# A fused decoder layer on one core: new hand-written engine orders for its first block

## The chip, the core and the metric

The kernel runs on one core of one Trainium2 chip. The time is the device time of one launch in microseconds (us); three launches of the kernel before gave 1197.27, 1198.33 and 1199.56 us.

## The reference

Four sequences of 512 rows, 512 wide. Each goes through attention, a selective state space model that reads a context tensor, and a feed-forward network, each added to the running rows:

```python
x = x + attn(layernorm(x))            # 16 heads of 32, causal mask and ALiBi bias, softmax
x = x + xattn(ctx, layernorm(x))      # conv of 4 taps, softplus dt, scan over time with 16 states, gate silu(z)
x = x + ffn(layernorm(x))             # 512 -> 1408 -> 512, weights as whole numbers, less 128, times a scale
# inside xattn, for each time step:
state = state * exp(d[..., None] * A) + (d * u)[..., None] * b[:, None, :]
y = einsum('bdn,bn->bd', state, c)
```

## The kernel before

The program has two blocks, and the second starts when every engine has left the first. The first (`mixers`) does attention and the state space model for all four sequences; the second (`feed_forward`) does the feed-forward network. Only the first is touched.

In the first block each engine works through a list of named steps in the order in which they are written, and an instruction that waits holds up everything behind it on its engine. The lists are three tables of text: `OPENING` (line 116) prepares sequence 0, `CYCLE` (line 138) finishes sequence b and prepares sequence b+1 (names with a `+`), once for b = 0, 1 and 2, and `CLOSING` (line 189) finishes sequence 3. `whole_plan` (line 242) strings them together, one list for each of the engines PE (TensorE), DVE (VectorE), ACT (ScalarE) and POOL (GpSimd) and one for SP, which issues every DMA. The waits are in the code of the steps and not in the tables, so a table decides only what stands behind what. PSUM banks of the projections are handed out in the order in which TensorE's list names them.

The steps that matter here, with the number of their pair, group or state n, and a half hf of a state:

- Attention. `score.p` makes the scores of pair p (32 pairs in a sequence) in PSUM; `max.p` (L903, DVE) finds the row maxima; `exps.p` (L1119, ACT) makes the probabilities; `turn.p` (L726, PE) transposes them; `turned.p` (L1129, ACT) empties PSUM; `weigh.p` (L741, PE) multiplies by v. `den.g`, `den_out.g`, `rec.g` and `scale.g` (L845, DVE) divide a group of heads by its sums, `pv_out.g` brings the group's result to SBUF, `wo.t.k` (L603) projects it and `add_wo.t` (L851, DVE) adds it to the rows.
- State space. `xin`, `tap`, `conv`, `tanh` and `u` make the convolution; `xdbl`, `dt`, `dt_out` (L1095, L1096), `exp` (L1101), `ln` (L1105), `near`, `mask` (L885), `less`, `more`, `sum` (L891) and `du` (L895) make dt and du. For state n: `product.n` (L1236, POOL) is du times a row of B, `decay.n.hf` (L1141, ACT) is exp(dt A), `scan.n.hf` (L912, DVE) is the recurrence over time, `turn_state.n.hf` (L757, PE) transposes half of the states into PSUM and `add_state.n.hf` (L925, for n = 0 L921, DVE) adds them times C.
- Projections `q`, `k`, `v` (L603, PE) follow `stats1`, `var1`, `rstd1`, `rows1` (layer norm) and `xnT`, `xnT_out` (transposed rows). `split_hi.g` and `split_lo.g` (L834) cut q and k in two parts, and `stack0.g` and `stack1.g` (SP) move them into place. `load_b.n` (SP) brings the row of B that `product.n` reads.

The waits that tie the state chain together:

```python
def product(G):                                   # POOL
    if n == 0:
        dt_done.wait(pool, "du", b, KC - 1)
    pool.wait_ge(b_loaded[G % BRING], 16 * (G // BRING + 1))
    if G >= SRING:                                # SRING = 2 buffers of states
        pool.wait_ge(st_filled, TT * (G - SRING + 1))
def state(b, n, hf):                              # PE, turn_state
    if hf == 0:
        pe.wait_ge(scan_done, 2 * (G + 1))
    for t in range(2 * hf, 2 * hf + 2):
        if TT * G + t >= 2:
            pe.wait_ge(y_added, TT * G + t - 1)   # two PSUM banks
```

So `product.n` may start once `turn_state.(n-2).1` is done, and `turn_state.n.1` once half of `add_state.n.0` is done.

## Time and profile before

| | us |
|---|---|
| median of three runs | 1198.33 |
| the profiled execution's own time | 1200.13 |
| its span, first to last instruction | 1197.8 |
| first block (to 925 us) | 925 |
| second block | 272.8 |

The profile is of one execution. Times in it count from its first instruction. Busy time of PE is that of matmuls whose ends are modelled; idle time is put down to what ended it. The first block is four stages in a row: the opening to 93.5 us, three turns of the cycle, and the closing to 925 us.

### The profile page before, as it was taken

Reading aid. Unit: us, or ns where it says so; the run is one execution under the profiler, and the core shown is the slowest. Engines: PE = TensorE matmul, PEld = TensorE weight load, DVE = VectorE, ACT = ScalarE, POOL = GpSimd, SP = SyncE. Lnnn points to the kernel's source line nnn. Section 1 sums busy time; section 2 is a strip of 40 time slices with the busy share of each in tenths; the row PEclk is TensorE's granted clock in tenths of the full one; section 3 lists DMA queues with packets and bytes.
Section 4 is the critical chain, followed back from the end, with each engine's and each line's share of the span. In section 5 each row is a group of like instructions: output and inputs, shape, how many; then the busy total and the mean of one; then the engine's idle time right before and its main releaser. Section 6 shows DMA issues by size and latency. Waiting matters only on the chain. (4 is left out here: it accounts for less than half of the span.)

```text
span 1197.8 us, 16090 instructions
## 1 busy us (share of the span) xinstructions
PE 1034.0 (86%) x5753; PEld 702.4 (59%) x5753; DVE 969.2 (81%) x1163; ACT 629.1 (53%) x1295; POOL 411.5 (34%) x143
## 2 busy tenths in 40 slices
PE   5499988589998868999885899887795999999997
PEld 1247565445666554556664455666644777878785
DVE  3698798889899888888988889888877976565645
ACT  2637578544677863566777446777637421111110
POOL 0554243544343444633434544155643000000000
PEclk9699999899999978999997899999887999999999
DMA  6023133101723310164230114447302102020100
GB/s 225 27 70 108 44 81 81 53 10 48 208 72 81 82 40 23 44 166 118 71 77 14 62 45 134 124 116 228 124 1 70 72 1 106 1 105 0 59 12 36
DMA packets 39182, 90.96 MB, mean 76 GB/s; under 512 B 7049, under 2 KB 7325, under 8 KB 36290
## 3 DMA queue, kind: packets, MB, share of 16 engines
q1 hardware_dynamic: 39106, 89.97, 25.1%
q8 instruction: 45, 0.74, 0.3%
q14 instruction: 31, 0.25, 0.1%
HBM read 56.26 MB, written 8.59 MB: 54 GB/s over the span
## 5 line engine op out<-in xcount | busy, mean ns | idle before, releaser
L1236 POOL TENSOR_TENSOR S<-du,Bbc 128x2048 f32<-128x2048 f32 x64 | 319.5, 4994 | 452.3 <-PE ps L757 398.5
L912 DVE TENSOR_TENSOR_SCAN S<-dA,S 128x1024 f32<-128x1024 f32 x128 | 321.4, 2529 | 5.3 <-POOL S L1236 5.0
L1141 ACT ACTIVATE dA<-dt,A_c 128x511 f32<-128x511 f32 x256 | 166.7, 714 | 50.2 <-DVE dt L891 43.4
L757 PE MATMUL ps<-ident,S 128*128 128x128 f32 x1024 | 150.1, 290 | 47.9 <-DVE yT L925 35.7
L925 DVE SCALAR_TENSOR_TENSOR yT<-ps,CT,yT 128x512 f32<-128x512 f32 x240 | 168.3, 741 | 28.5 <-PE ps L757 27.8
L757 PEld LDWEIGHTS ps<-ident,S 128*128 128x128 f32 x1024 | 121.5, 148 | 88.7 <-issue 49.3
L1119 ACT ACTIVATE probs<-ps,nmax 128x128 f32<-128x128 f32 (+3 forms) x256 | 132.0, 525 | 50.8 <-DVE nmax L903 50.3
L1400 PE MATMUL ps<-xhi,whi 128*128 128x512 f32 x352 | 139.6, 397 | 0.0
L1400 PE MATMUL ps<-xlo,whi 128*128 128x512 f32 x352 | 139.3, 396 | 0.0
L903 DVE TENSOR_REDUCE nmax<-ps 128x2 f32<-128x256 f32 (+3 forms) x128 | 102.2, 815 | 38.0 <-PE ps L717 37.5
L1590 ACT ACTIVATE fa<-ps,sg_c 128x512 f32<-128x512 f32 x44 | 30.4, 690 | 191.1 <-PE ps L1400 191.1
L1129 ACT ACTIVATE PT<-ps 128x256 f32<-128x256 f32 (+3 forms) x128 | 89.0, 706 | 75.3 <-PE ps L726 50.7
L603 PE MATMUL ps<-wvo,xnT 128*128 128x512 f32 x256 | 123.0, 619 | 0.0
L726 PE MATMUL ps<-ident,probs 128*128 128x128 f32 x640 | 101.2, 299 | 23.1 <-ACT probs L1119 22.4
L726 PEld LDWEIGHTS ps<-ident,probs 128*128 128x128 f32 x640 | 79.3, 153 | 55.0 <-ACT probs L1119 39.0
L741 PE MATMUL ps<-PT,v 128*32 128x128 f32 x1280 | 92.9, 289 | 7.4 <-ACT xnT L1192 6.3
L741 PEld LDWEIGHTS ps<-PT,v 128*32 128x32 f32 x1280 | 64.4, 114 | 30.8 <-issue 21.0
L603 PEld LDWEIGHTS ps<-wvo,xnT 128*128 128x128 f32 x256 | 47.2, 197 | 58.3 <-issue 57.0
L1509 DVE SCALAR_TENSOR_TENSOR fa<-fa,ps 128x512 f32<-128x512 f32 x44 | 30.2, 686 | 61.1 <-ACT fa L1590 61.0
L715 PE MATMUL ps<-heads 98*128 98x128 f32 (+2 forms) x192 | 69.5, 384 | 10.8 <-ACT PT L1129 10.5
L1400 PEld LDWEIGHTS ps<-xhi,whi 128*128 128x128 f32 x352 | 66.3, 188 | 16.8 <-DVE xlo L1501 0.8
L1400 PEld LDWEIGHTS ps<-xlo,whi 128*128 128x128 f32 x352 | 66.3, 188 | 15.8
(127 smaller groups left out, 1623.3 us busy)
## 6 DMA issues: line engine op xcount, KB each, us to landing
heads<-parts SPq DMA_DIRECT2D x192, 128.0 KB
Bbc<-b_rows SPq DMA_DIRECT2D x64, 256.0 KB, 3.4
weights<-in_ffn_w SPq DMA_DIRECT2D x11, 768.0 KB, 5.5
rows<-in_x SPq DMA_DIRECT2D x4, 1024.0 KB, 5.5
wvo<-in_WvT SPq DMA_DIRECT2D x4, 1024.0 KB, 5.1
residual<-in_x SPq DMA_DIRECT2D x4, 1024.0 KB, 5.7
wvo<-in_WoT SPq DMA_DIRECT2D x4, 1024.0 KB, 7.0
x_dram<-residual SPq DMA_DIRECT2D x4, 1024.0 KB, 4.8
```

The costliest lines, as they stand in the source:

```text
L603: mm = pe.matmul(ring.bank(job)[0:rows, :], lhsT, rhs, start=(i == 0), stop=(i == count - 1))
L726: mm = pe.transpose(cut(ps[:, 2 * (p % 2) + a, :], jk), cut(probs[:, p % 2, a, :], jk), ident[:])
L741: mm = pe.matmul(pv[r, i * P:(i + 1) * P], v[:, jk, g * P + HD * hh:g * P + HD * hh + HD], cut(PT[:, p % 2, a, :], jk), start=(jk == 0), s ...
L757: mm = pe.transpose(cut(ps[:, 6 + t % 2, :], c), cut(S[:, G % SRING, c, :], t), ident[:])
L903: dve.tensor_reduce(nmax[:, p % 2, :], ps[:, 2 * (p % 2):2 * (p % 2) + 2, 0:cols], AX.X, ALU.max, negate=True).then_inc(maxed.sem, 1)
L912: dve.tensor_tensor_scan(flat(S[:, G % SRING, c, :]), flat(dA[:, G % 2, c, :]), flat(S[:, G % SRING, c, :]), 0.0, ALU.mult, ALU.add).then_ ...
L925: dve.scalar_tensor_tensor(out=yT[:, t, :], in0=ps[:, 6 + t % 2, :], scalar=CT[b % 2][:, t, n:n + 1], in1=yT[:, t, :], op0=ALU.mult, op1=A ...
L1119: ins = act.activation(probs[:, p % 2, a, 0:cols], ps[:, 2 * (p % 2) + a, 0:cols], ACT.Exp, bias=nmax[:, p % 2, a:a + 1], accum_out=den[:, ...
L1129: act.activation(PT[:, p % 2, :, 0:cols], ps[:, 2 * (p % 2):2 * (p % 2) + 2, 0:cols], ACT.Copy).then_inc(pt_emptied.sem, 1)
L1141: ins = act.activation(dA[:, G % 2, c, 1:], dt[b % 2][:, c, 1:], ACT.Exp, scale=A_c[:, c, n:n + 1])
L1236: pool.tensor_tensor(S[:, G % SRING, :, :], du[b % 2][:], Bbc[:, G % BRING, :].unsqueeze(1).broadcast_to([P, KC, SEQ]), ALU.mult).then_inc ...
L1400: mm = pe.matmul(o, r(a), r(b), start=(first and i == 0), stop=(last and i == len(terms) - 1))
```

## The change

The three tables are written anew. No step is added or removed: on every engine each table holds the same steps as before, in another order. In `OPENING` 55 of TensorE's 58 steps, 45 of DVE's 51, 35 of ACT's 44 and 12 of POOL's 13 keep their order among themselves; SP's list is the same. In `CYCLE` it is 154 of 233, 124 of 171 and 106 of 154 on TensorE, DVE and ACT, all of POOL's 26, and 21 of SP's 31; in `CLOSING` 103 of 175, 85 of 125, 83 of 125, 22 of 25 and 18 of 30. The new orders come from a longer search over a replay of the lists, which took the mean over durations shifted a little at random. Of the diff, the lines that are spoken of below:

```diff
 OPENING = {
     "PE": """
...
-        xnT.1.0 xnT.2.0 xnT.3.0 q.0.0 q.0.1 q.0.2 q.0.3 k.0.0 k.0.1 k.0.2 k.0.3 q.1.0 q.1.1 q.1.2 q.1.3 k.1.0 k.1.1 k.1.2 k.1.3 turn_state.0.0
-        turn_state.0.1 v.0.0 v.0.1 v.0.2 turn_state.1.0 turn_state.1.1 v.0.3 v.1.0 v.1.1 v.1.2 v.1.3 v.2.0 v.2.1 v.2.2 v.2.3 v.3.0 v.3.1 v.3.2 v.3.3
+        xnT.1.0 xnT.2.0 xnT.3.0 q.0.0 q.0.1 q.0.2 q.0.3 k.0.0 k.0.1 k.0.2 k.0.3 q.1.0 q.1.1 q.1.2 q.1.3 k.1.0 k.1.1 k.1.2 turn_state.0.0 k.1.3 v.0.0
+        turn_state.0.1 v.0.1 v.0.2 v.0.3 turn_state.1.0 turn_state.1.1 v.1.0 v.1.1 v.1.2 v.1.3 v.2.0 v.2.1 v.2.2 v.2.3 v.3.0 v.3.1 v.3.2 v.3.3
...
     "DVE": """
-        conv.0.1 conv.0.2 conv.1.1 conv_end.0 conv.1.2 conv.2.1 conv_end.1 conv.2.2 u.0 conv.3.1 conv.3.2 conv_end.2 conv_end.3 u.1 u.2 u.3 CT_out.0
-        stats1.0 stats1.1 near.0 near.1 stats1.2 stats1.3 var1.0 near.2 near.3 mask.0 mask.1 mask.2 mask.3 sum.0 sum.1 sum.2 sum.3 du.0 du.1 du.2 du.3
+        conv.0.1 stats1.0 conv.0.2 conv.1.1 conv_end.0 conv.1.2 conv.2.1 u.0 conv_end.1 conv.2.2 conv.3.1 conv.3.2 conv_end.2 conv_end.3 stats1.1 u.1
+        u.2 u.3 CT_out.0 stats1.2 stats1.3 var1.0 near.0 near.1 near.2 near.3 mask.0 sum.0 mask.1 mask.2 mask.3 sum.1 sum.2 sum.3 du.0 du.1 du.2 du.3
...
     "ACT": """
-        tap.0 tap.1 tap.2 tanh.0 tap.3 tanh.1 tanh.2 tanh.3 xdbl_out.0 dt_out.0 dt_out.1 exp.0 exp.1 dt_out.2 dt_out.3 exp.2 exp.3 ln.0 rows1.0
-        rows1.1 rows1.2 rows1.3 xnT_out.0 xnT_out.1 xnT_out.2 decay.0.0 decay.0.1 decay.1.0 xnT_out.3 q_out.0 k_out.0 split_hi.0 decay.1.1 decay.2.0
+        tap.0 tap.1 tap.2 tanh.0 tap.3 tanh.1 tanh.2 tanh.3 xdbl_out.0 dt_out.0 dt_out.1 dt_out.2 dt_out.3 exp.0 exp.1 exp.2 exp.3 ln.0 rows1.0
+        rows1.1 rows1.2 rows1.3 xnT_out.0 xnT_out.1 xnT_out.2 xnT_out.3 q_out.0 k_out.0 q_out.1 split_hi.0 decay.0.0 decay.0.1 decay.1.0 decay.1.1
...
     "POOL": """
-        rstd1.0 less.0 less.1 less.2 less.3 more.0 more.1 more.2 more.3 product.0 product.1 product.2 product.3""",
+        rstd1.0 less.0 more.0 less.1 less.2 less.3 more.1 more.2 more.3 product.0 product.1 product.2 product.3""",
...
 CYCLE = {
     "PE": """
-        score.0 score.1 q.2.0 q.2.1 q.2.2 turn_state.2.1 turn.0 q.2.3 turn.1 score.2 turn_state.3.0 score.3 k.2.0 k.2.1 turn.2 weigh.0 k.2.2 k.2.3
-        score.4 weigh.1 weigh.2 turn.3 turn.4 turn_state.3.1 q.3.0 q.3.1 score.5 score.6 weigh.3 weigh.4 q.3.2 turn_state.4.0 q.3.3 turn.5 turn.6
+        score.0 score.1 q.2.0 q.2.1 q.2.2 q.2.3 turn.0 turn_state.2.1 k.2.0 score.2 turn.1 turn_state.3.0 k.2.1 score.3 weigh.0 weigh.1 turn.2 k.2.2
+        k.2.3 turn.3 score.4 turn_state.3.1 q.3.0 turn.4 weigh.2 weigh.3 weigh.4 score.5 score.6 turn_state.4.0 q.3.1 q.3.2 turn_state.4.1 turn.5
...
     "DVE": """
-        max.0 max.1 scan.3.1 add_state.2.1 max.2 max.3 scan.4.0 max.4 add_state.3.0 split_lo.1 scan.4.1 add_state.3.1 max.5 max.6 add_state.4.0
-        scan.5.0 max.7 add_state.4.1 max.8 recip.0 scan.5.1 scan.6.0 max.9 scale.0 scan.6.1 max.10 conv+.0.1 add_state.5.0 conv+.0.2 add_state.5.1
+        max.0 max.1 scan.3.1 add_state.2.1 max.2 add_state.3.0 max.3 split_lo.1 scan.4.0 max.4 scan.4.1 add_state.3.1 max.5 max.6 add_state.4.0
+        scan.5.0 max.7 add_state.4.1 max.8 recip.0 scan.5.1 scan.6.0 scan.6.1 max.9 scale.0 add_state.5.0 max.10 add_state.5.1 max.11 add_state.6.0
...
-        add_state.9.1 max.22 max.23 CT_out+.0 add_state.10.0 scan.11.0 recip.2 max.24 max.25 add_state.10.1 scan.11.1 scan.12.0 near+.0 scan.12.1
-        near+.1 near+.2 near+.3 add_state.11.0 mask+.0 mask+.1 max.26 max.27 add_state.11.1 scan.13.0 mask+.2 add_state.12.0 max.28 max.29 mask+.3
-        scan.13.1 add_state.12.1 add_state.13.0 max.30 max.31 stats1+.0 stats1+.1 stats1+.2 stats1+.3 var1+.0 scan.14.0 scale.2 recip.3 add_state.13.1
-        scan.14.1 add_state.14.0 scale.3 add_wo.0 sum+.0 sum+.1 scan.15.0 sum+.2 sum+.3 du+.0 du+.1 du+.2 du+.3 scan.15.1 add_state.14.1
-        add_state.15.0 add_wo.1 stats2.0 scan+.0.0 scan+.0.1 add_state.15.1 add_wo.2 stats2.1 stats2.2 add_wo.3 stats2.3 var2.0 skip.0 add_state+.0.0
+        scan.10.1 add_state.9.1 max.22 max.23 add_state.10.0 CT_out+.0 scan.11.0 scan.11.1 recip.2 max.24 max.25 add_state.10.1 near+.0 scan.12.0
+        scan.12.1 near+.1 near+.2 near+.3 add_state.11.0 mask+.0 mask+.1 add_state.11.1 max.26 max.27 mask+.2 mask+.3 scale.2 max.28 add_state.12.0
+        max.29 scan.13.0 scan.13.1 max.30 max.31 stats1+.0 stats1+.1 stats1+.2 stats1+.3 recip.3 add_state.12.1 add_state.13.0 var1+.0 scan.14.0
+        scale.3 scan.14.1 add_wo.0 stats2.0 add_state.13.1 add_state.14.0 sum+.0 sum+.1 du+.0 du+.1 scan.15.0 sum+.2 sum+.3 du+.2 du+.3 scan.15.1
+        add_wo.1 add_wo.2 add_state.14.1 add_state.15.0 scan+.0.0 scan+.0.1 add_wo.3 stats2.1 add_state.15.1 stats2.2 stats2.3 skip.0 var2.0 scan+.1.0
...
     "SP": """
...
-        stack1.3 store_b+.0 load_b.14 load_b.15 load_x+.0 load_b+.0 load_b+.1 load_b+.2 load_b+.3 load_wv+.0 stack1+.0 stack0+.0 store_x2.0 load_b+.4
-        load_b+.5 load_res+.0""",
...
+        load_b.14 stack1.3 store_b+.0 load_x+.0 load_b.15 load_b+.0 load_wv+.0 load_b+.1 load_b+.2 load_b+.3 stack1+.0 load_b+.4 load_b+.5 stack0+.0
+        store_x2.0 load_res+.0""",
...
 CLOSING = {
     "PE": """
-        turn_state.2.1 score.0 q.2.0 q.2.1 score.1 q.2.2 q.2.3 turn.0 turn.1 score.2 score.3 weigh.0 turn_state.3.0 weigh.1 turn.2 turn.3 score.4
+        score.0 q.2.0 q.2.1 q.2.2 score.1 turn_state.2.1 turn.0 q.2.3 turn.1 score.2 score.3 weigh.0 turn_state.3.0 k.2.0 k.2.1 turn.2 turn_state.3.1
...
     "DVE": """
-        max.0 add_state.2.1 max.1 scan.3.1 max.2 max.3 scan.4.0 max.4 split_lo.1 add_state.3.0 add_state.3.1 max.5 max.6 scan.4.1 max.7 max.8 scan.5.0
+        max.0 max.1 scan.3.1 add_state.2.1 max.2 max.3 add_state.3.0 add_state.3.1 max.4 max.5 scan.4.0 scan.4.1 scan.5.0 split_lo.1 max.6 max.7
```

## Rows read from the trace of the kernel before

**Rows 1.** Busy time by stage: stretch, its us, then each engine's busy us.

```profile
core 0: us, PE busy (x) PEld busy (x) DVE busy (x) ACT busy (x) POOL busy (x), PEclk, DMA share, GB/s
0.00:93.50 93.50, 62.46 (x167) 28.95 (x167) 61.97 (x71) 41.32 (x61) 33.31 (x18) 0.84 0.35 109
...
312.70:526.90 214.20, 187.91 (x1159) 121.98 (x1158) 192.80 (x216) 137.38 (x289) 97.38 (x28) 0.94 0.28 77
...
743.10:925.00 181.90, 146.15 (x988) 102.33 (x986) 151.97 (x165) 121.63 (x301) 87.05 (x38) 0.91 0.37 116
925.00:1197.80 272.80, 258.34 (x1121) 205.84 (x1121) 176.31 (x282) 54.59 (x71) 3.02 (x3) 0.99 0.12 44
```

**Rows 2.** Waits of DVE in the cycle's second turn, 312.7 to 526.9: us, times, longest.

```profile
DVE nmax L903 <- PE ps L717: 7.9, 8, 2.1
DVE yT L925 <- PE ps L757: 6.1, 6, 1.9
```

**Rows 3.** Timeline of ACT in the opening: start, us, instruction, idle time before it.

```profile
31.73 1.16 ACT L1101 ACTIVATE du<-du 128x512 f32<-128x512 f32 x2
...
34.63 0.69 ACT L1095 ACTIVATE du<-ps,dtb_c 128x512 f32<-128x512 f32 x1 [0.44 <-PE ps L603]
...
54.06 3.78 ACT L1141 ACTIVATE dA<-dt,A_c 128x511 f32<-128x511 f32 x6 [6.28 <-DVE dt L891]
57.74 0.57 ACT L1029 ACTIVATE xnT<-ps 128x512 f32<-128x512 f32 x1
```

**Rows 4.** Timeline of PE in the opening.

```profile
58.37 2.08 PE L603 MATMUL ps<-xnT,WqT 128*128 128x512 f32 x2 [8.66 <-ACT xnT L1029]
60.24 5.73 PE L603 MATMUL ps<-xnT,WkT 128*128 128x512 f32 x8
65.81 3.60 PE L603 MATMUL ps<-xnT,WqT 128*128 128x512 f32 x8
...
72.67 1.04 PE L757 MATMUL ps<-ident,S 128*128 128x128 f32 x8
```

**Rows 5.** Timeline of DVE in the opening.

```profile
53.95 2.48 DVE L895 TENSOR_TENSOR du<-dt,u 128x512 f32<-128x512 f32 x4
61.05 10.94 DVE L912 TENSOR_TENSOR_SCAN S<-dA,S 128x1024 f32<-128x1024 f32 x3 [4.62 <-POOL S L1236]
...
74.64 2.28 DVE L912 TENSOR_TENSOR_SCAN S<-dA,S 128x1024 f32<-128x1024 f32 x1
```

**Rows 6.** Timeline of DVE at the handover in the cycle's second turn.

```profile
413.89 0.42 DVE L903 TENSOR_REDUCE nmax<-ps 128x2 f32<-128x256 f32 x1 [2.14 <-PE ps L717]
...
449.58 1.41 DVE L925 SCALAR_TENSOR_TENSOR yT<-ps,CT,yT 128x512 f32<-128x512 f32 x2 [1.92 <-PE ps L757]
...
460.25 5.82 DVE L912 TENSOR_TENSOR_SCAN S<-dA,S 128x1024 f32<-128x1024 f32 x1
...
471.61 0.69 DVE L851 TENSOR_TENSOR residual<-ps,residual 128x512 f32<-128x512 f32 x1 [2.77 <-PE ps L603]
...
484.32 1.41 DVE L925 SCALAR_TENSOR_TENSOR yT<-ps,CT,yT 128x512 f32<-128x512 f32 x2 [1.52 <-PE ps L757]
```

**Rows 7.** Timeline of PE at the same handover.

```profile
434.89 1.94 PE L757 MATMUL ps<-ident,S 128*128 128x128 f32 x8 [4.68 <-DVE yT L925]
```

**Rows 8.** Timeline of POOL, two products of the second turn and of the closing.

```profile
459.40 4.53 POOL L1236 TENSOR_TENSOR S<-du,Bbc 128x2048 f32<-128x2048 f32 x1
...
745.25 4.54 POOL L1236 TENSOR_TENSOR S<-du,Bbc 128x2048 f32<-128x2048 f32 x1 [5.31 <-DMA Bbc<-b_rows]
```

**Rows 9.** Timeline of DVE, start of the cycle's second turn.

```profile
325.27 0.42 DVE L903 TENSOR_REDUCE nmax<-ps 128x2 f32<-128x256 f32 x1 [1.59 <-PE ps L717]
```

**Rows 10.** Timeline of DVE, start of the closing.

```profile
745.86 6.08 DVE L912 TENSOR_TENSOR_SCAN S<-dA,S 128x1024 f32<-128x1024 f32 x1
```

**Rows 11.** Waits of DVE in the closing, 743.1 to 925: us, times, longest.

```profile
DVE nmax L903 <- PE ps L717: 13.0, 13, 2.5
DVE yT L925 <- PE ps L757: 8.3, 11, 2.2
```

More of the change, by code:

```diff
@@ new lines @@
+        score.0 score.1 q.2.0 q.2.1 q.2.2 q.2.3 turn.0 turn_state.2.1 k.2.0 score.2 turn.1 turn_state.3.0 k.2.1 score.3 weigh.0 weigh.1 turn.2 k.2.2
+        k.2.3 turn.3 score.4 turn_state.3.1 q.3.0 turn.4 weigh.2 weigh.3 weigh.4 score.5 score.6 turn_state.4.0 q.3.1 q.3.2 turn_state.4.1 turn.5
+        turn.6 q.3.3 score.7 score.8 k.3.0 k.3.1 weigh.5 k.3.2 turn.7 turn.8 weigh.6 k.3.3 turn_state.5.0 den.0.0 weigh.7 score.9 rec.0.0 score.10
+        xin+.0.0 turn.9 turn_state.5.1 score.11 xin+.0.1 turn_state.6.0 weigh.8 weigh.9 turn.10 turn.11 weigh.10 score.12 score.13 xin+.1.0 xin+.1.1
@@ new lines @@
+        turn.12 turn_state.6.1 turn.13 weigh.11 score.14 score.15 weigh.12 turn.14 xin+.2.0 xin+.2.1 score.16 turn_state.7.0 weigh.13 weigh.14 turn.15
+        xin+.3.0 xin+.3.1 turn_state.7.1 turn.16 score.17 score.18 turn_state.8.0 weigh.15 weigh.16 den.1.0 turn.17 turn.18 turn_state.8.1 score.19
+        weigh.17 weigh.18 score.20 rec.1.0 turn_state.9.0 turn.19 turn.20 xdbl+.0.0 weigh.19 score.21 xdbl+.0.1 xdbl+.0.2 turn.21 xdbl+.0.3 weigh.20
+        turn_state.9.1 dt+.0.0 score.22 score.23 weigh.21 turn_state.10.0 CT+.0.0 dt+.1.0 turn.22 turn.23 turn_state.10.1 den.2.0 score.24 score.25
@@ new lines @@
+        dt+.2.0 dt+.3.0 weigh.22 turn.24 weigh.23 turn.25 score.26 turn_state.11.0 turn_state.11.1 turn_state.12.0 score.27 weigh.24 weigh.25 turn.26
+        turn.27 rec.2.0 score.28 weigh.26 score.29 turn.28 weigh.27 turn_state.12.1 turn.29 score.30 score.31 weigh.28 turn.30 weigh.29 turn.31
+        turn_state.13.0 wo.0.0 den.3.0 weigh.30 weigh.31 turn_state.13.1 rec.3.0 wo.0.1 wo.0.2 wo.0.3 wo.0.4 wo.1.0 wo.1.1 wo.1.2 turn_state.14.0
+        wo.1.3 wo.1.4 xnT+.0.0 xnT+.1.0 turn_state.14.1 wo.2.0 wo.2.1 wo.2.2 wo.2.3 wo.2.4 wo.3.0 wo.3.1 wo.3.2 wo.3.3 wo.3.4 turn_state.15.0 xnT+.2.0
@@ L199 @@
-        rec.2.0 weigh.26 weigh.27 score.30 score.31 turn_state.11.0 weigh.28 weigh.29 turn.30 turn.31 weigh.30 turn_state.11.1 turn_state.12.0
-        turn_state.12.1 den.3.0 wo.0.0 weigh.31 rec.3.0 wo.0.1 wo.0.2 wo.0.3 wo.0.4 wo.1.0 wo.1.1 wo.1.2 wo.1.3 turn_state.13.0 turn_state.13.1 wo.1.4
-        wo.2.0 wo.2.1 wo.2.2 turn_state.14.0 wo.2.3 wo.2.4 wo.3.0 wo.3.1 wo.3.2 wo.3.3 wo.3.4 turn_state.14.1 turn_state.15.0 turn_state.15.1 y.0.0
-        y.1.0 y.2.0 y.3.0 g.0.0 g.1.0 g.2.0 g.3.0""",
@@ new lines @@
+        turn.14 weigh.13 turn.15 score.16 weigh.14 turn_state.6.1 rec.0.0 score.17 weigh.15 turn.16 turn_state.7.0 turn.17 turn_state.7.1 weigh.16
+        weigh.17 score.18 score.19 turn.18 turn.19 score.20 score.21 den.1.0 weigh.18 weigh.19 turn_state.8.0 turn.20 turn.21 score.22 turn_state.8.1
+        score.23 rec.1.0 weigh.20 weigh.21 turn.22 turn.23 score.24 turn_state.9.0 score.25 weigh.22 weigh.23 turn.24 turn.25 turn_state.9.1
+        turn_state.10.0 turn_state.10.1 weigh.24 score.26 weigh.25 score.27 den.2.0 turn.26 turn.27 score.28 score.29 weigh.26 weigh.27 rec.2.0
@@ L222 @@
     "POOL": """
[L223 to L224 removed]
+        product.4 product.5 product.6 product.7 shift.0 shift.1 product.8 product.9 product.10 shift.2 shift.8 product.11 product.12 shift.3
+        product.13 product.14 shift.9 product.15 shift.4 shift.5 rstd2.0 shift.6 shift.7 rstd3.0 shift.10""",
```

104 lines of the change are left out of this document (47 added, 57 removed).

## The prediction

> **What bounds the kernel now.** I read the busy time by stage first, then DVE's waits in one turn, then the timelines of the opening, the handover from one sequence to the next, and the start of the closing.
>
> The second block takes 272.8 us and is not touched, so the change works on 925 us [rows 1]. In the cycle's second turn no engine fills the stretch: of 214.2 us DVE is busy for 192.8, TensorE for 187.9 [rows 1]. The reader should see that the two share the role of the bound: DVE's idle 21.4 us go mostly to waits on TensorE (7.9 us for scores, 6.1 us for turned states [rows 2]), and TensorE waits in turn for DVE to empty its two banks of states, once for 4.68 us [rows 7]. A search over orders can win at most these waits, and one thing more, which is hidden inside the busy time. A scan that has DVE's two inputs to itself takes 2.28 us [rows 5]. One that started 0.85 us behind a product on POOL took 5.82 us: it began at 460.25 and ended at 466.07, and the product ended at 463.93, so it was over 2.14 us after the product, almost a whole scan later [rows 6, 8]. A product that starts under a waiting scan thus costs 3.5 us. So orders have two prices here, waits and collisions, and both can be read from rows.
>
> **The change part by part.** No instruction comes or goes, so every term is a wait or a collision that an order removes, moves or makes. I follow the new lists in four places with the durations of the rows.
>
> *Opening, the state chain.* Before, two of the exponentials (1.16 us) ran between the second and the third dt, where ACT would have had to wait for TensorE anyway: the fourth dt still waited 0.44 us [rows 3]. Now all four dt stand ahead of them, so the logarithm and all that follows is later by up to 1.16 us; a layer-norm statistic (0.65 us from start to start) put ahead of `u.1` makes that up to 1.8. Pairing `less.0` with `more.0` gives back some of it on DVE, which can do `sum.0` early; I take 0.6. So the last `du`, which ended at 56.43, ends near 57.6, and the first scan, which waits for the first product, starts 1.1 us later than at 61.05 [rows 5].
>
> *Opening, TensorE.* `xnT_out.3` stood behind three decays that waited for the last `sum` until 54.06; it ran at 57.74 and TensorE sat idle for 8.66 us in front of `q.0.3` [rows 3, 4]. Now it stands ahead of the decays. That wait goes, and the projections run about 8 us earlier. But the next thing in the list is `turn_state.0.0`, which needs `scan.0.1`. The first three scans took 10.94 us from 61.05, of which the third took about 2.2, so the second ended near 69.8 [rows 5], and now near 70.9. TensorE, through with its projections near 61.5, waits there instead, 9 us or more. It used to reach that step at 72.67 [rows 4], so only about 1 us (the step `k.1.3` aside) is won, and the price of the wait is paid later: after the wait of 8.66 us eight matmuls took 5.73 us against 3.60 us for the next eight, and the two first ones 2.08 against 0.90 (a quarter of 3.60) [rows 4], together 3.3 us. The work from there to the end of the opening, continuous before, then ends 3.3 - 0.9 = 2.4 us later; DVE's chain says 1.1 us. I take +2.0, with bounds of 0 and +3.3.
>
> *Start of a turn, three times.* The four projections of `q.2` go ahead of `turn_state.2.1`, and DVE's second `add_state` waits about 1.7 us for it. In exchange `score.4` no longer keeps DVE waiting where it did, 1.59 us in front of `max.4` [rows 9]; but `max.7`, behind two halves of states and the last of q.3 on TensorE, waits 2.6 us where it waited 0.3. Over the first 40 us the new waits come to 0.5 us more than the old. I take +0.5 a turn, bounds -1.0 and +2.0; three turns give +1.5. The projections hide nothing here: they sit on TensorE, which is what DVE waits for.
>
> *Handover, three times.* Four of DVE's waits go, wholly or nearly: 2.14 us in front of `max.24`, filled by `scan.11.1`, which now stands ahead of it; 1.92 in front of `add_state.13.0`; 2.77 in front of `add_wo.0`, since the output projections no longer stand behind `turn_state.14.0`; 1.52 in front of `add_state.15.0` [rows 6]. Together 8.35 us. TensorE's 4.68 us [rows 7] shrink by 2 us, as `add_state.11.1` comes ahead of `max.26`, but that feeds the same waits and is not counted again. Against it stand three new ones. `scale.2` now stands in front of `max.28` and waits for `rec.2.0`, behind two transposes: 1.7 us. `scale.3` in front of `scan.14.1` waits for `pv_out.3`: 1.6 us. And the two halves of `scan.13` run behind `add_state.12.0`, just when `turn_state.12.1` lets `product.14` go: one collision more, 3.5 us, while that of `scan.14.1` stays. 6.8 us in all; the difference is -1.5 us a turn. Bounds: -8.4 (nothing new waits) and +2.0 (the new waits double and one old wait stays). Three turns give -4.5.
>
> *Closing.* Two rows of B are now loaded ahead of the store of the rows, which held them up: `product.4` waited 5.31 us for that load [rows 8] and then fell on `scan.3.1`, which took 6.08 us [rows 10]. Now the scan comes first and finishes alone: 6.08 - 2.28 = 3.8 us less, of which DVE gives back some 1.3 us waiting for `score.1`, behind three projections. -2.5. In the rest of the closing DVE waits 13.0 and 8.3 us [rows 11]; a twentieth of that, 1 us, is all I credit to orders that I did not follow. -3.5, bounds -10 and +3.
>
> The middle of a turn, some 50 us, I leave at nothing: DVE is busy there nearly without a break, so no wait is there to be won; if a product starts to fall on a scan there, it costs 3.5 us each time (the rival below). The SP lists are reordered, but each load still waits for a product long past, and rows of B lie ready; if that cover went, one load of B would show as in [rows 8].
>
> Sum: +2.0 + 1.5 - 4.5 - 3.5 = -4.5 us. The profiled execution took 1200.13 us (span 1197.8 and 2.3 around it), so it would be 1195.6; the median of the runs is 1.8 us below the profiled one, hence 1198.3 - 4.5 = 1193.8, and I say 1194.
>
> **The rivals.** *A large gain.* If the new waits of the handover don't appear, each turn gains 8.4 instead of 1.5 us and the sum is -4.5 - 20.7 = -25; half of it gives 1186, all of it 1173. For it speaks that waits and collisions are there to be removed in every turn; against it, that every engine's list is strictly in order and what is moved ahead of a wait comes to wait itself, as TensorE does in the opening.
>
> *No change.* Each removed wait returns a few steps on, since DVE and TensorE are both nearly full. Handover and closing shrink to half their terms: +3.5 - 2.25 - 1.75 = -0.5, 1198.
>
> *Slower: products on scans.* In the middle of each turn one more scan is caught by a product: 3 x 3.5 = +10.5, in sum +6, 1204. It decides from the point where collisions cost more than 1.5 us a turn, less than half of one. For it: DVE's list fixes where scans stand, but a product starts when a transpose on TensorE is done, so a TensorE late or early by 1 us makes or breaks a collision; the new handover already has one by my reckoning. Against it: the orders were chosen under durations that were shifted, and in the new lists `add_state` and `max` often stand right behind the step that lets a product go. Those two read PSUM. The Trainium skill (GPSIMD Engine Reference, Specifications) says that GpSimd contends for its SBUF interfaces with VectorE instructions that have two SBUF inputs; by that rule scans collide and row maxima don't, and the trace agrees with it for the scan, 5.82 against 2.28 us.
>
> **How the numbers follow.** What the runs can tell from no change is about 0.2%, 2.4 us. Forecast, a gain of 2.4 to 12 us: 0.42. Large gain: 0.13. No change: 0.20. Slower: 0.25. So faster 0.55, same 0.20, slower 0.25. The range goes from 1183 to 1203 us: that leaves out the larger part of the large gain (0.08) and the worse part of the slower case (0.12). The forecast's own range is 1186 to 1196.
>
> **What the changed profile would show.** Right: `q.0.3` without its wait and a new wait of 9 us or more in front of the first `turn_state`, followed by matmuls as slow as those at 60.24; the first scan near 62; turns of about 213 us; no wait in front of `max.24` and `add_wo.0`, new ones in front of the third and fourth `scale`; `scan.13.1` at about 5.8 us; `product.4` of the closing released by TensorE and not by a load. Wrong: scans over 3 us in other places, a turn over 215 us, or a turn under 209 us, where the new waits did not come.

## The result, and the profile after

The changed kernel takes 1167.61 us (median of four runs, 1166.09 to 1168.84) against 1197.80 us (1196.11 to 1199.56) of the kernel before on the same chip: a ratio of 0.9741, 95% interval 0.9725 to 0.9757. That is 30 us less where 4.5 us less were forecast; the forecast range ended at 1183 us. The profiled execution took 1168.63 us, with a span of 1166.3 us. The tables now take two lines more, so a line of before has a number higher by 2 here (L912 is L914, L885 is L887, L757 is L759); in the experiments the shift differs by a line or two. Ratios are taken over executions in the faster state alone (within 1.5% of the kernel's fastest); of the kernels below only the one with the new tail and scan 14 moved had slower ones, three of ten.

Busy time by stage of the kernel after (columns as in [rows 1]): opening, the three turns of the cycle with the second one in full, closing, second block.

```profile
core 0: us, PE busy (x) PEld busy (x) DVE busy (x) ACT busy (x) POOL busy (x), PEclk, DMA share, GB/s
0.00:94.90 94.90, 61.33 (x167) 29.16 (x168) 60.40 (x71) 41.84 (x62) 32.40 (x18) 0.82 0.36 111
...
309.90:514.80 204.90, 186.98 (x1158) 121.79 (x1157) 190.71 (x216) 137.13 (x289) 97.00 (x28) 0.96 0.28 81
...
719.90:893.30 173.40, 138.13 (x989) 96.42 (x987) 148.46 (x165) 118.70 (x297) 88.83 (x38) 0.94 0.38 118
893.30:1166.30 273.00, 258.88 (x1121) 206.82 (x1121) 176.33 (x282) 54.68 (x72) 3.02 (x3) 0.98 0.12 44
```

Against [rows 1] the second turn is 9.3 us shorter with nearly the same busy time on TensorE (187.0 for 187.9 us) and 2.1 us less on DVE. What went is mostly idle time, and this on both engines at once (DVE's fell from 21.4 to 14.2 us). Measured from the first score of a sequence to the first score of the next, the difference is spread like this:

| stage | before, us | after, us | difference | predicted |
|---|---|---|---|---|
| opening | 92.46 | 93.54 | +1.1 | +2.0 |
| first turn | 219.4 | 213.0 | -6.4 | -1.0 |
| second turn | 214.2 | 205.0 | -9.2 | -1.0 |
| third turn | 216.2 | 205.0 | -11.2 | -1.0 |
| closing | 182.7 | 176.7 | -6.0 | -3.5 |
| second block | 272.8 | 273.0 | +0.2 | 0 |

The miss is in the turns: -26.8 us where -3 were forecast. Cut at the same steps, the second turn reads:

| from, to | before, us | after, us |
|---|---|---|
| first score to `max.24` (start and middle) | 102.0 | 102.4 |
| `max.24` to the end of `max.31` | 39.1 | 29.8 |
| to the end of `scan.15.1` | 28.5 | 31.0 |
| to the next first score (tail) | 44.6 | 41.8 |

So it is in the handover, between `max.24` and `max.31`, and a little in the tail. In the second turn the waits of DVE on TensorE are these (answering [rows 2]), and in the fence behind them two lines of before that [rows 2] does not have:

```profile
DVE nmax L905 <- PE ps L719: 6.1, 9, 1.7
DVE yT L927 <- PE ps L759: 5.5, 8, 1.9
DVE xnT L847 <- PE ps L605: 2.2, 3, 1.1
```

```profile
DVE residual L851 <- PE ps L603: 2.8, 1, 2.8
DVE yT L921 <- PE ps L611: 1.6, 1, 1.6
```

The two sums of [rows 2], 7.9 and 6.1 us, have become 6.1 and 5.5, and 2.2 came anew. These two lines of before are gone, and so are four smaller ones (1.0, 0.8, 0.7 and 0.3 us): all of DVE's waits in the turn fell from 21.2 to 13.8 us. So 7.4 of the 9 us are waits, but no line says what set them free. The timeline of DVE there, in the second turn (answering [rows 6]; the third row is the masks, L887, and the scans are L914):

```profile
409.00 0.42 DVE L905 TENSOR_REDUCE nmax<-ps 128x2 f32<-128x256 f32 x1 [1.68 <-PE ps L719]
...
419.15 1.41 DVE L927 SCALAR_TENSOR_TENSOR yT<-ps,CT,yT 128x512 f32<-128x512 f32 x2 [0.63 <-PE ps L759]
420.48 1.28 DVE L887 SCALAR_TENSOR_TENSOR scr<-rows,scr 128x512 f32<-128x512 f32 x2
421.68 1.40 DVE L927 SCALAR_TENSOR_TENSOR yT<-ps,CT,yT 128x512 f32<-128x512 f32 x2
...
432.36 4.46 DVE L914 TENSOR_TENSOR_SCAN S<-dA,S 128x1024 f32<-128x1024 f32 x2
...
448.96 0.69 DVE L847 TENSOR_TENSOR xnT<-ps,xnT 128x512 f32<-128x512 f32 x1 [0.68 <-PE ps L605]
449.57 6.43 DVE L914 TENSOR_TENSOR_SCAN S<-dA,S 128x1024 f32<-128x1024 f32 x1
455.93 0.66 DVE L853 TENSOR_TENSOR residual<-ps,residual 128x512 f32<-128x512 f32 x1
...
474.22 1.41 DVE L927 SCALAR_TENSOR_TENSOR yT<-ps,CT,yT 128x512 f32<-128x512 f32 x2 [1.95 <-PE ps L759]
```

The products of the same stretch on POOL (answering [rows 8]) and, in the fence behind them, the step `turn_state.12.0` on TensorE (answering [rows 7]):

```profile
421.42 4.75 POOL L1238 TENSOR_TENSOR S<-du,Bbc 128x2048 f32<-128x2048 f32 x1 [8.55 <-PE ps L759]
...
435.20 5.96 POOL L1238 TENSOR_TENSOR S<-du,Bbc 128x2048 f32<-128x2048 f32 x1 [3.19 <-PE ps L759]
...
449.33 4.53 POOL L1238 TENSOR_TENSOR S<-du,Bbc 128x2048 f32<-128x2048 f32 x1
```

```profile
422.57 1.22 PE L759 MATMUL ps<-ident,S 128*128 128x128 f32 x8 [1.30 <-DVE yT L927]
```

The reader should see three things. The scan that was to be caught, `scan.13.1`, is the second of the two at 432.36: they took 4.46 us together, so neither was held up; it began 0.64 us before `product.14` (435.20), and it was the product that took longer. `scan.14.1`, 0.24 us behind its product, took 6.43 us; that collision stayed. And the two masks at 420.48 took 1.28 us together and were through before `product.13` started at 421.42. The row of these masks is the one to compare with before, and the prediction had not looked at it. The kernel before, on DVE, on POOL and on ScalarE in the same place:

```profile
426.47 5.61 DVE L885 SCALAR_TENSOR_TENSOR scr<-rows,scr 128x512 f32<-128x512 f32 x2 [0.77 <-ACT scr L1105]
...
426.56 4.97 POOL L1236 TENSOR_TENSOR S<-du,Bbc 128x2048 f32<-128x2048 f32 x1 [10.38 <-PE ps L757]
...
422.54 0.60 ACT L1129 ACTIVATE PT<-ps 128x512 f32<-128x512 f32 x1 [0.61 <-PE ps L741]
423.16 1.28 ACT L1105 ACT_TABLE_LOAD   x1
424.45 1.91 ACT L1105 ACTIVATE scr<-du 128x2048 f32<-128x2048 f32 x1
```

The two masks took 5.61 us, 4.3 us too much: they waited for the logarithm (L1105), which stood behind `turned.25` (the row at 422.54) on ScalarE, and when it came the second mask fell on `product.13`. In the change the logarithm stands one step earlier. TensorE's wait of [rows 7] is the consequence: 4.68 us before, 1.30 us after.

### The profile page after: what moved, and what is told of

The parts are those of the page before. It is cut to its first block and busy times, and to the rows that moved or that the text cites. A ratio compares the mean times of both kernels' runs of the same rounds, so it can differ in the third digit from the quotient of the medians.

```text
span 1166.3 us, 16090 instructions
## 1 busy us (share of the span) xinstructions
PE 1029.5 (88%) x5753; PEld 701.0 (60%) x5753; DVE 958.0 (82%) x1163; ACT 629.2 (54%) x1295; POOL 415.4 (36%) x143
## 5 line engine op out<-in xcount | busy, mean ns | idle before, releaser
L914 DVE TENSOR_TENSOR_SCAN S<-dA,S 128x1024 f32<-128x1024 f32 x128 | 311.8, 2462 | 6.3 <-ACT dA L1143 5.4
L759 PE MATMUL ps<-ident,S 128*128 128x128 f32 x1024 | 146.3, 285 | 30.3 <-DVE yT L927 20.2
L759 PEld LDWEIGHTS ps<-ident,S 128*128 128x128 f32 x1024 | 120.7, 147 | 70.4 <-issue 46.1
L1592 ACT ACTIVATE fa<-ps,sg_c 128x512 f32<-128x512 f32 x44 | 30.3, 688 | 191.1 <-PE ps L1402 191.1
```

Of the source, the lines that this page charges most:

```text
L759: mm = pe.transpose(cut(ps[:, 6 + t % 2, :], c), cut(S[:, G % SRING, c, :], t), ident[:])
L914: dve.tensor_tensor_scan(flat(S[:, G % SRING, c, :]), flat(dA[:, G % 2, c, :]), flat(S[:, G % SRING, c, :]), 0.0, ALU.mult, ALU.add).then_ ...
```

## Experiments

Seventeen kernels, all timed against the kernel before; ratios have 95% intervals.

**Which table.** Each of the three new tables alone in the kernel before.

> The kernel before with the new opening table alone. Theory (the opening costs a little and gives nothing later): TensorE's 8.7 us wait moves to the first turn_state, the first score comes about 1 us later, as in the full change, and the rest is a shift: 1197 to 1200 us, +0 to +2 us. Rival (the opening feeds later stages better): faster by 3 us or more.

Measured: 1200.20 us, ratio 1.0018 (1.0009 to 1.0028). The opening alone costs 2 us, as its term said.

> The kernel before with the new cycle table alone. Theory (the gain sits in the three turns, which were 6 to 11 us shorter each in the profile of the full change): 1170 to 1174 us, 24 to 28 us faster than before. Rival (stages lean on each other, so that the new cycle needs the new opening or closing): under 20 us faster.

Measured: 1167.72 us, 0.9747 (0.9731 to 0.9764). The cycle alone gives the whole gain.

> The kernel before with the new closing table alone. Theory (the closing's own 6 us in the full change come from its own order): 1190 to 1193 us, 5 to 8 us faster. Rival (that part was won because the new cycle hands over a better state, the first score of the closing included): within 3 us of before.

Measured: 1190.70 us, 0.9939 (0.9922 to 0.9957), 7.5 us less. The three do not add: by the ratios, of 1198 us, +2.2 - 30.3 - 7.3 = -35.4, against -31.0. From its first score to DVE's last step the old closing takes 179.2 us behind the old cycle and 174.3 behind the new one, the new closing 172.1 and 172.6: most of what the new closing gains comes already with the new cycle.

**One move on ScalarE.** In the kernel before, the logarithm goes one step forward; nothing else changes.

```diff
 CYCLE, ACT
-        dt_out+.3 exp+.2 exp+.3 turned.24 turned.25 ln+.0 decay.13.0 pv_out.2
+        dt_out+.3 exp+.2 exp+.3 turned.24 ln+.0 turned.25 decay.13.0 pv_out.2
```

> The kernel before with one move in ACT's cycle list: turned.25 goes behind the logarithm, as in the kernel after. Theory A (mask.1, which took 5.0 us under product.13, was a third of a turn's gain): the logarithm ends 1 us earlier, mask.1 starts before the product and takes 0.7 us, and DVE passes 4 us on in each turn: 1184 to 1190 us. Theory B (the mask's collision is taken back by the waits on TensorE that follow it): the mask is alone, but the turns are shorter by less than 1.5 us each: 1193 to 1198 us.

Measured: 1177.85 us, 0.9837 (0.9818 to 0.9856). More than the theory asked for: 20 us of the 30 by one exchange of neighbours (by 6.1, 6.0 and 8.0 us in the three turns). The logarithm on ScalarE, the masks on DVE, the product on POOL and `turn_state.12.0` on TensorE:

```profile
415.09 1.91 ACT L1105 ACTIVATE scr<-du 128x2048 f32<-128x2048 f32 x1
...
417.27 1.28 DVE L885 SCALAR_TENSOR_TENSOR scr<-rows,scr 128x512 f32<-128x512 f32 x2
...
418.21 4.75 POOL L1236 TENSOR_TENSOR S<-du,Bbc 128x2048 f32<-128x2048 f32 x1 [10.38 <-PE ps L757]
...
421.56 1.22 PE L757 MATMUL ps<-ident,S 128*128 128x128 f32 x8 [0.40 <-DVE yT L925]
```

The masks begin 0.94 us ahead of the product and cost 1.28 us; TensorE's wait of 4.68 us [rows 7] is 0.40. The second turn is 208.2 us, 6.0 less, from a collision of 4.3 us.

**The move undone in the kernel after.**

```diff
 CYCLE, ACT
-        turned.24 exp+.3 ln+.0 turned.25 pv_out.2
+        turned.24 exp+.3 turned.25 ln+.0 pv_out.2
```

> The kernel after with the reverse move: turned.25 ahead of the logarithm again. Theory A: the masks come 1 to 1.5 us later, product.13 catches one of them, and each turn is about 4 us longer: 1177 to 1182 us. Theory B: the collision comes back and the turns stay within 1.5 us: 1167 to 1172 us.

Measured: 1185.71 us, 0.9896 (0.9875 to 0.9918), 18 us more than the kernel after, and again more than the theory's 14. The masks on DVE, their product on POOL, and `turn_state.12.0`:

```profile
428.50 6.06 DVE L887 SCALAR_TENSOR_TENSOR scr<-rows,scr 128x512 f32<-128x512 f32 x2 [1.52 <-ACT scr L1107]
...
427.84 4.50 POOL L1238 TENSOR_TENSOR S<-du,Bbc 128x2048 f32<-128x2048 f32 x1 [8.43 <-PE ps L759]
...
435.36 1.94 PE L759 MATMUL ps<-ident,S 128*128 128x128 f32 x8 [7.67 <-DVE yT L927]
```

The wait of TensorE is back, at 7.67 us, and its eight transposes behind the wait take 1.94 us again.

**Is it the collision, or the late logarithm itself?** The logarithm stays late, and the two masks go behind the steps that the collision held up.

```diff
 (kernel after, with the logarithm late as above) CYCLE, DVE
-        mask+.0 mask+.1 add_state.11.1 max.26 max.27
+        add_state.11.1 max.26 max.27 mask+.0 mask+.1
```

> The kernel after with turned.25 ahead of the logarithm (the move that cost 18 us), and the two masks behind add_state.11.1, max.26 and max.27 on DVE, which read PSUM and fill most of product.13. Theory (it was the collision of a mask with the product that cost the time): most of it comes back, 1167 to 1175 us, with masks of 0.7 to 1.8 us. Rival (it was the late logarithm itself, or the row sums and decays behind it on ACT): 1182 to 1187 us.

Measured: 1171.10 us, 0.9768 (0.9742 to 0.9794): 14.6 of the 18 us come back with the logarithm as late as before, and the four masks still take 6.89 us. It was the collision, through the steps that stood behind it. The same two masks moved in the kernel before:

```diff
 CYCLE, DVE
-        mask+.0 mask+.1 max.26 max.27 add_state.11.1 scan.13.0
+        add_state.11.1 max.26 max.27 mask+.0 mask+.1 scan.13.0
```

> The kernel before with the two masks behind add_state.11.1, max.26 and max.27 on DVE; ACT's list is untouched. Theory (collision): a gain near that of moving the logarithm alone, 1177 to 1188 us, some of it lost since the masks then meet the smaller operations on POOL. Rival (late logarithm): within 4 us of before, 1195 to 1200 us.

Measured: 1191.02 us, 0.9925 (0.9898 to 0.9951), with runs from 1185 to 1198. Only 7 us by the medians (9 by the ratio), between the two ranges. Counted from the turn's first score, `product.13` and the first two masks start later than before (at 116.0 and 118.6 us, before 114.7 and 114.6) and still meet; `scan.13.0` stands right behind them:

```profile
424.98 4.53 POOL L1236 TENSOR_TENSOR S<-du,Bbc 128x2048 f32<-128x2048 f32 x1 [10.38 <-PE ps L757]
...
427.53 4.21 DVE L885 SCALAR_TENSOR_TENSOR scr<-rows,scr 128x512 f32<-128x512 f32 x2
431.67 3.37 DVE L912 TENSOR_TENSOR_SCAN S<-dA,S 128x1024 f32<-128x1024 f32 x1
```

The profiled execution of this kernel is its slowest run. That less is won here because the masks now hold up the scan is a reading of these rows; no run separates it.

**The second collision.** In the kernel after, `scan.14.1` changes places so that `product.15` passes ahead of it.

```diff
 CYCLE, DVE
-        scale.3 scan.14.1 add_wo.0 stats2.0 add_state.13.1 add_state.14.0
+        scale.3 add_state.13.1 add_wo.0 stats2.0 scan.14.1 add_state.14.0
```

> The kernel after with one move in DVE's cycle list: scan.14.1 goes behind add_state.13.1, add_wo.0 and stats2.0, steps that read PSUM or one SBUF tensor, so that product.15 runs beside these and not under the scan. Theory (a collision on the handover's path costs its 4 us of DVE only as far as DVE has other work to do then): scan.14.1 drops from 6.4 to 2.3 us, turn_state.14.0 starts about 2 us earlier, and each turn is 1 to 3 us shorter: 1159 to 1165 us. Rival (DVE's collision is no bound there, TensorE's output projections are): 1166 to 1169 us, no change from the kernel after.

Measured: 1155.02 us, 0.9640 (0.9615 to 0.9665): 12.6 us faster than the kernel after, and faster than both kernels by more than their intervals. The product and the scan of the second turn:

```profile
441.76 4.54 POOL L1238 TENSOR_TENSOR S<-du,Bbc 128x2048 f32<-128x2048 f32 x1
...
446.44 2.27 DVE L914 TENSOR_TENSOR_SCAN S<-dA,S 128x1024 f32<-128x1024 f32 x1
```

In the profile the second and third turn are 3.6 and 3.5 us shorter, for a collision of 6.43 - 2.27 = 4.16 us: here it had most of its price. The first turn is 7.3 us shorter, 2.9 of it ahead of `max.24`, where the lists are the same; that part is not the collision's. In the kernel before with the early logarithm the same collision was removed as well:

```diff
 CYCLE, DVE (and the early logarithm on ACT)
-        scan.14.0 scale.2 recip.3 add_state.13.1 scan.14.1
+        scan.14.0 scan.14.1 scale.2 recip.3 add_state.13.1
```

> The kernel before with the logarithm ahead of turned.25 on ACT and scan.14.1 directly behind scan.14.0 on DVE, ahead of product.15. Theory (the two collisions of the handover were what the old order could have been rid of by two moves): scan.14.1 takes 2.3 us, 3 to 4.5 us a turn on top of the first move's 21 us: 1164 to 1170 us, the time of the whole new plan. Rival (the second collision is covered by the wait for the output projections, which the old order still has): 1174 to 1179 us.

Measured: 1180.77 us, 0.9865 (0.9845 to 0.9885): nothing beyond the early logarithm. The scan took its 2.2 us, and DVE then stood in front of the states of TensorE:

```profile
444.77 4.47 DVE L911 TENSOR_TENSOR_SCAN S<-dA,S 128x1024 f32<-128x1024 f32 x2
...
454.21 1.41 DVE L924 SCALAR_TENSOR_TENSOR yT<-ps,CT,yT 128x512 f32<-128x512 f32 x2 [3.00 <-PE ps L756]
```

**The collision that was charged.** In the kernel after, `scan.13.1` is put where `product.14` must catch it.

```diff
 CYCLE, DVE
-        scan.13.0 scan.13.1 max.30 max.31
+        scan.13.0 max.30 scan.13.1 max.31
```

> The kernel after with max.30 ahead of scan.13.1 on DVE, so that the scan starts about 2 us later, after product.14, and collides with it as the prediction had charged. Theory A (a collision costs its length): scan.13.1 takes 6 us, each turn is 3.5 to 6 us longer: 1178 to 1186 us. Theory B (the cover of other waits takes most of it): each turn is at most 2 us longer: 1167 to 1174 us.

Measured: 1180.96 us (1169.22 to 1185.35), 0.9837 (0.9773 to 0.9902). The scan, its product, and DVE's waits for the output of a group of heads in the second turn:

```profile
440.27 4.07 DVE L914 TENSOR_TENSOR_SCAN S<-dA,S 128x1024 f32<-128x1024 f32 x1
...
437.66 4.53 POOL L1238 TENSOR_TENSOR S<-du,Bbc 128x2048 f32<-128x2048 f32 x1 [5.18 <-PE ps L759]
```

```profile
DVE xnT L847 <- PE ps L605: 6.3, 3, 4.8
```

A collision of 1.8 us (4.07 less 2.28) costs 13 us over three turns (1.0, 6.7 and 6.6 in the profiled execution). `max.31` stands behind it, and the last probabilities, sums and `scale` follow that: DVE's waits in front of `scale` grew from 2.2 to 6.3 us. The runs spread by 16 us, one of the four being as fast as the kernel after, so the size is rough. TensorE's granted clock from `max.24` to `max.31` is also lower here, 0.78 for 0.94, and how much of the 13 us is the clock's is not separated.

**The output projections.** In the kernel before they go ahead of `turn_state.14.0`, as in the change.

```diff
 CYCLE, PE
-        wo.0.1 turn_state.14.0 wo.0.2 wo.0.3 wo.0.4 wo.1.0 wo.1.1 turn_state.14.1
+        wo.0.1 wo.0.2 wo.0.3 wo.0.4 wo.1.0 wo.1.1 turn_state.14.0 turn_state.14.1
 CYCLE, DVE
-        scan.14.1 add_state.14.0 scale.3 add_wo.0
+        scan.14.1 scale.3 add_wo.0 add_state.14.0
```

> The kernel before with the output projections of two tiles ahead of turn_state.14.0 on TensorE, and scale.3 and add_wo.0 ahead of add_state.14.0 on DVE, as in the kernel after. Theory (the handover's waits were worth their size): the 2.3 us of TensorE and the 2.8 us of DVE in front of the first output row go, 2 to 4 us a turn: 1186 to 1192 us. Rival (the wait only moves to turn_state.14.0 and the states behind it): within 3 us of before, or slower.

Measured: 1194.50 us (1188.88 to 1197.72), 0.9958 (0.9938 to 0.9978). The wait in front of `add_wo.0` [rows 6] is worth 4 us over three turns, not 3 x 2.77.

**The last 10 us.** The early logarithm gives 20 us, the new cycle 30. Two kernels add the output projections to the early logarithm, the second of them frees scan 14 as well.

```diff
 CYCLE, DVE of the second (the other moves as above)
-        scan.14.0 scale.2 recip.3 add_state.13.1 scan.14.1 add_state.14.0 scale.3 add_wo.0
+        recip.3 scan.14.0 scan.14.1 scale.2 add_state.13.1 scale.3 add_wo.0 add_state.14.0
```

> The kernel before with two moves: the logarithm ahead of the 26th transposed pair on ScalarE (1177.9 alone, 21 us less) and the output projections of the first row tiles ahead of turn_state.14.0 on TensorE with the first add to the rows ahead of add_state.14.0 on VectorE (1194.5 alone, 4 us less). The new cycle alone gives 1167.7, so 10 us are without a cause. Theory: these output projections are the rest, because with the masks out of the way the wait for the output projections and the transposes of state 14 is next on the chain: 1168 to 1174. Rival: the 10 us are spread over many small moves, or belong to the tail, where the order of the layer norm's statistics and the last scans counts: 1174 to 1180, no more than the sum of the two alone less a few us.

Measured: 1178.26 us, 0.9835 (0.9817 to 0.9853).

> The same two moves, and in VectorE's list both halves of scan 14 ahead of the third and fourth scale, so that they no longer fall on product 15. In the new orders freeing this scan gave 12.6 us; in the old ones with the early logarithm nothing (1180.8 against 1177.9). Theory: it was worth nothing there because the transposes of state 14 stood in front of the output projections, and what VectorE then waited for was TensorE; with the projections ahead of them the collision gets its price of 3 to 4 us a turn: 8 to 12 us below the kernel with two moves, 1158 to 1170. Rival: the price depends on something else in the new lists (order of scales and statistics): within 3 us of the kernel with two moves.

Measured: 1179.40 us (1174.42 to 1186.81), 0.9850 (0.9802 to 0.9898). Both theories fell. In the second kernel the collision is gone and the wait in front of the last `scale` shows where it went:

```profile
DVE xnT L843 <- ACT xnT L1190: 3.0, 1, 3.0
```

Then the turn was cut in two at a step that old and new lists share (`rec.3.0` on TensorE, the step behind `recip.3` or `scan.14.0` on DVE, the one behind `turned.31` on ScalarE) and joined the other way: old head with early logarithm and new tail, and new head with old tail.

```diff
 CYCLE, PE behind rec.3.0, in the first (the second has it the other way round)
-        wo.0.1 turn_state.14.0 wo.0.2 wo.0.3 wo.0.4 wo.1.0 wo.1.1 turn_state.14.1 wo.1.2
+        wo.0.1 wo.0.2 wo.0.3 wo.0.4 wo.1.0 wo.1.1 wo.1.2 turn_state.14.0 wo.1.3 wo.1.4 xnT+.0.0 xnT+.1.0 turn_state.14.1
...
 CYCLE, DVE
-        scan.14.0 scale.2 recip.3 add_state.13.1 scan.14.1 add_state.14.0 scale.3 add_wo.0
+        scan.14.0 scale.2 recip.3 scale.3 scan.14.1 add_wo.0 stats2.0 add_state.13.1 add_state.14.0
...
 CYCLE, ACT
-        den_out.3 decay.15.0 decay.15.1 pv_out.3 decay+.0.0 rows1+.0
+        pv_out.3 den_out.3 rows1+.0 rows1+.1 rows1+.2 rows1+.3 decay.15.0 decay.15.1
...
```

> The kernel before with the early logarithm (1177.9), and in the cycle's lists everything from rec.3.0 on TensorE, from the step behind recip.3 on VectorE and from den_out.3 on ScalarE on as the change has it: the tail of every turn is new, head and middle are old. The new cycle alone gives 1167.7. Theory: the last 10 us belong to the tail (output projections, statistics and last scans as a whole, which leaves the start of the next turn and of the closing better placed): 1165 to 1171. Rival: they belong to the middle, from the 25th to the last row maxima, where the new lists need 29.8 us and the old ones with the early logarithm 34.7 us: 1174 to 1180.

Measured: 1177.81 us, 0.9832 (0.9804 to 0.9859): the new tail is worth nothing behind the old head. Its DVE waits for the last group of heads, where the kernel after waits 0.68 us:

```profile
451.99 0.69 DVE L846 TENSOR_TENSOR xnT<-ps,xnT 128x512 f32<-128x512 f32 x1 [5.25 <-PE ps L604]
```

> The new cycle in the old kernel (1167.7) with the tail of every turn, from the same steps on, as it was before. If the tail holds the last 10 us: 1174 to 1180. If head and middle hold them: 1165 to 1171. If the parts only work together, both kernels of this pair lie near 1176.

Measured: 1188.57 us, 0.9927 (0.9908 to 0.9946): 21 us worse than the new cycle as a whole, worse than old head and old tail with the early logarithm, and outside all three ranges. Neither half alone shows the 10 us; they were measured only with both. Stretch from `max.24` to the end of `max.31` in its three turns, which has the new lists on every engine (columns as in [rows 1]), and below it the same stretch of the third turn in the kernel with the whole new cycle:

```profile
199.20:229.80 30.60, 23.68 (x176) 16.16 (x175) 27.05 (x30) 25.05 (x54) 17.81 (x7) 0.89 0.17 53
408.20:439.90 31.70, 24.80 (x176) 17.91 (x175) 27.45 (x30) 25.12 (x55) 18.23 (x7) 0.84 0.15 51
616.90:651.40 34.50, 27.34 (x176) 18.76 (x175) 26.78 (x30) 25.58 (x56) 17.53 (x7) 0.75 0.14 47
```

```profile
606.90:636.90 30.00, 22.25 (x176) 15.62 (x175) 27.31 (x30) 25.68 (x56) 18.07 (x7) 0.94 0.15 54
```

With the same steps in the same order this stretch takes 30.0 to 34.5 us, longer where the granted clock is lower. Up to 4.5 us of a turn thus go with the clock, and the 10 us are 3.3 a turn: a rival to the order of the steps that these runs do not separate.

Last, the first of the two with scan 14 moved:

```diff
 CYCLE, DVE
-        scale.3 scan.14.1 add_wo.0 stats2.0 add_state.13.1 add_state.14.0
+        scale.3 add_state.13.1 add_wo.0 stats2.0 scan.14.1 add_state.14.0
```

> The first of the three with scan.14.1 moved behind the first output add, so that product 15 passes ahead of it, as in the kernel where that gave 12.6 us. If the order of the tail gives the collision of this scan its price: 8 to 13 us below the first of the three. If the price comes from the middle of the new lists: within 3 us of it.

Measured: 1185.79 us (1174.43 to 1199.24), 0.9881 (0.9847 to 0.9916). It decides nothing: behind the old head `scale.3` is so late that `product.15` had passed `scan.14.1` already, so there was no collision left to free.

**One more try at a better kernel.** The kernel with scan 14 freed, and the load of a bias from PSUM (`bo_out`, a wait of 5.3 us in the first turn of the kernel after, 3.8 with scan 14 freed) moved behind `add_state.5.0`.

```diff
-                steps.insert(steps.index(("scale", 0, 0)) + 1, ("bo_out", 0, 0))
+                steps.insert(steps.index(("add_state", 0, (5, 0))) + 1, ("bo_out", 0, 0))
```

> The kernel after with scan.14.1 freed of product.15, as in the run that took 1155 us, and in the first turn the read-out of the output bias one step later on DVE, behind add_state.5.0, so that 1.4 us of work lie beside TensorE's 5.1 us for that bias. Theory: 1153 to 1154.5 us. Rival (the wait is covered later in the turn): 1155 to 1156 us.

Measured: 1156.17 us (1152.84 to 1163.62), 0.9644 (0.9624 to 0.9663), the same as without it. 1155 us stays the best.

## Why the prediction was wrong

**The step that failed is the handover term**, -1.5 us a turn, bounds -8.4 and +2.0. A turn as a whole changed by -6.4, -9.2 and -11.2 us. Of that the stretch from `max.24` to the end of `scan.15.1` has -6.6, -6.8 and -7.1 us, inside the bounds but not by their mechanism, and the tail, for which there was no term, -2.7, -2.8 and -3.1. What failed in the term is its count of collisions: it charged one that did not come and left out the one whose removal gave most of the gain. Its waits came out near the sum: 8.35 us to go and 3.3 to come, 5.0 less, where DVE's idle time in the stretch fell from 8.2 to 3.8 us in the second turn. Going through the term:

*A collision that was not in the sum.* The prediction found the second price of an order, the collision, and looked for it at the scans alone. `mask` has two SBUF inputs as a scan has, and in the kernel before one mask a turn lay under a product, 4.3 us too long (4.93, 5.00 and 4.90 us for 0.68 in the three turns). Its removal is 20 of the 30 us in the old lists, shown from both sides (20 us less by one move in the old lists, 18 us more by its reversal in the new ones, 14.6 of these back when the steps behind the masks go ahead of them). It is also why TensorE waited 4.68 us [rows 7]: the prediction put that wait down to the place of `add_state.11.1` behind `max.26`, gave it 2 us and did not count them.

*A collision that was charged and did not come.* `scan.13` was read as running just when `product.14` is let go, 3.5 us a turn. It started 0.64 us earlier than the product and paid nothing. Which of two neighbours starts first was within the error of the reckoning, and it decides over all or nothing; where it was forced the other way, the kernel lost 13 us.

*The waits.* All named new ones came, smaller than charged: `scale.2` 1.11 for 1.7 us, `scale.3` 0.68 for 1.6. Of the four to be removed, two went (in front of `add_state.13.0`, now 0.15 us, and of `add_wo.0`), that of `max.24` went from 2.14 to 1.68, and that of `add_state.15.0` stayed, 1.95 for 1.52 us. That the sum came near all the same is in part luck: waits that it had not named went as well, the longest of 1.78 us in front of `max.29`.

*The price of a microsecond.* Collisions were priced at their own length. The runs show prices from nothing to more than twice the length: the mask's 4.3 us cost 6.0 us in the second turn; the 1.8 us of the forced `scan.13.1` some 4 us a turn; `scan.14.1`, 4.2 us too long, 3.6 us a turn in the new lists and nothing in the old ones, where DVE then waited 3.0 us for TensorE instead. What stands behind the late step has a part in the price, as the masks put behind those steps show; whether the other engine is late already is read from waits. A price above the length came with a lower granted clock: from `max.24` to `max.31` of the second turn it is 0.94 in the kernel after and 0.82 with the logarithm late. The clock is not all of it: with the masks behind, it is 0.75 and the turn is still 3.4 us shorter than with the logarithm late alone.

**The 10 us beyond the early logarithm** are shown to belong to no single move that was tried and to neither half of the turn. With the new tail behind the old head the freed time turns up as a wait on TensorE. Which of the many small moves are needed together, and how much of it is the clock, stays open.

**What held.** The opening: +2.0 forecast, +2 us in the kernel with that table alone (+1.1 in the profile of the whole change). `q.0.3` runs without its wait, and TensorE waits 9.91 us in front of the first `turn_state`, whose matmuls then take twice their time (1.97 against 1.04 us), as the prediction said they would:

```profile
47.74 4.18 PE L605 MATMUL ps<-xnT,WqT 128*128 128x512 f32 x8
...
58.63 2.74 PE L605 MATMUL ps<-xnT,WkT 128*128 128x512 f32 x6
71.28 1.97 PE L759 MATMUL ps<-ident,S 128*128 128x128 f32 x8 [9.91 <-DVE S L914]
...
63.21 10.20 DVE L914 TENSOR_TENSOR_SCAN S<-dA,S 128x1024 f32<-128x1024 f32 x3 [5.39 <-ACT dA L1143]
```

The first scan starts at 63.21 us, not near 62, as it now waits for its decay on ScalarE and not for the product, which the prediction had not seen; three scans take 10.20 us for 10.94 [rows 5]. Start and middle of the second turn, from the first score to `max.24`, changed by +0.4 us where +0.5 and nothing were forecast; in the first and third turn it is +2.9 and -1.0.

In the closing, `product.4` is released by TensorE and no longer by a load, and `scan.3.1` takes 2.28 us, both as predicted [rows 8, 10]:

```profile
721.37 6.24 POOL L1238 TENSOR_TENSOR S<-du,Bbc 128x2048 f32<-128x2048 f32 x1 [4.24 <-PE ps L759]
...
720.98 2.28 DVE L914 TENSOR_TENSOR_SCAN S<-dA,S 128x1024 f32<-128x1024 f32 x1
```

But the gain did not come at that place: `max.8` starts 33.3 us behind the first score, before 28.0. It came later in the closing. DVE's waits of the whole stage (answering [rows 11], 13.0 and 8.3 us) show it in the turned states:

```profile
DVE nmax L905 <- PE ps L719: 13.3, 12, 2.5
...
DVE yT L927 <- PE ps L759: 2.5, 5, 0.9
```

Collisions add a part: over 2.28 us each, the scans of the closing took 9.7 us too long before and 3.3 now, while the three `split_lo`, one of them now under a product, went from 0.3 to 4.3.

**The rivals.** The large gain had 0.13 and was reasoned from waits that do not return; its direction was right and its mechanism only in part, since the new waits did come and the collision of the mask made the difference; that its 1173 us lie near the result is luck to that extent. Its sign, a turn under 209 us, came in two of three turns, and the new waits with it. That lists in strict order only move a wait about, the argument against it, holds for single moves (output projections, scan 14 in the old lists) and not for the set of them. The slower case, one more scan caught in the middle of each turn, did not occur: in the turns the only other scan over 3 us is `scan.14.0` of the third, 3.36.
